# Products with V of cross attention: two bursts of two key tiles per quad in place of four bursts of one

## The diff under test

The four key tiles of a quad's products with V are made in two bursts of two tiles, at units 9 and 14 of the next quad; the products, their order and their operands are the same. The waits ahead of the first tile stay ahead of the first burst, and the signal of the last tile stays behind it, which now comes at unit 14 of the next quad in place of unit 2 of the one after.

```diff
-        PV_AT = (8, 10, 13, 2)
+        PV_AT, TILES = (9, 14), TT // 2
...
                     back = 1 if jj >= PV_AT[0] else 2
                     if jj in PV_AT and not (first and q < back) and q - back < NQUAD:
-                        pq, kt = q - back, PV_AT.index(jj)
-                        if kt == 0:
+                        pq, burst = q - back, PV_AT.index(jj)
+                        if burst == 0:
                             wait_copied(pe, b, pq * QU + QU - 1)
                             pe.wait_ge(v_in[pq % 2], (2 * b + pq // 2 + 1) * 16 * TT)
                             if not (first and pq < 1):
                                 pe.wait_ge(o_done, b * NQUAD + pq)
-                        for h in range(QUAD):
-                            last = nc.tensor.matmul(acc[32 * h:32 * h + 32], v[:, pq % 2, h, kt, :],
-                                                    pT[:, pq % 2, h, :, kt, :], start=kt == 0, stop=kt == TT - 1,
-                                                    tile_position=(0, 32 * h))
-                        if kt == TT - 1:
+                        for kt in range(burst * TILES, burst * TILES + TILES):
+                            for h in range(QUAD):
+                                last = nc.tensor.matmul(acc[32 * h:32 * h + 32], v[:, pq % 2, h, kt, :],
+                                                        pT[:, pq % 2, h, :, kt, :], start=kt == 0, stop=kt == TT - 1,
+                                                        tile_position=(0, 32 * h))
+                        if burst == TT // TILES - 1:
                             last.then_inc(pv_done, 1)
```

## What the kernel has to compute

```python
x = x + attn(layernorm(x))
Q, K, V = heads(layernorm(x), Wq, bq), heads(ctx, Wk, bk), heads(ctx, Wv, bv)   # B, 16, 512, 16
scores = einsum('bhqd,bhkd->bhqk', Q, K) / sqrt(16) + adj
scores = where(mask == 0, -inf, scores)
weights = softmax(scores, axis=-1)
out = einsum('bhqk,bhkd->bhqd', weights, V)
x = x + out.transpose(0, 2, 1, 3).reshape(b, s, E) @ Wo.T + bo
x = x + ffn(layernorm(x))
```

## Baseline

| what | before |
|---|---|
| median of three runs (lowest to highest) | 1870.53 us (1865.97 to 1879.51) |
| the profiled execution: time, span | 1870.95 us, 1869.4 us |
| TensorE busy, whole span | 1683.5 us (90%) |
| VectorE busy | 1345.8 us (72%) |
| ScalarE busy | 1032.4 us (55%) |
| score products of cross attention, first to last start | 696.2 to 1208.6 us |
| one exponential of 128x512 on ScalarE, mean | 723 ns |
| one copy of 128x512 on ScalarE, mean | 573 ns |
| one copy of 128x512 on VectorE, mean | 686 ns |
| one bias and row extreme of 128x512 on VectorE, mean | 687 ns |

### One profiled run, no edit

One profiled execution on the slowest core, in us unless ns is written; L12 is line 12 of the kernel. 1 busy time (PEld: TensorE's weight loads), 2 busy tenths in 40 slices (PEclk: granted clock), 3 DMA queues, 4 the chain that ended last, 5 costly groups with the idle time before them and its releaser, 6 DMA issues. The chain is left out here.

```text
span 1869.4 us, 39159 instructions
## 1 busy us (share of the span) xinstructions
PE 1683.5 (90%) x10116; PEld 1016.4 (54%) x10117; DVE 1345.8 (72%) x3881; ACT 1032.4 (55%) x2063; POOL 591.6 (32%) x702
## 2 busy tenths in 40 slices
PE   4885899999969979999999999968689999999998
PEld 3543455555546656665565656547545455555554
DVE  3665777777626769999999999824554487877883
ACT  1233466766735659999999999924322122222221
POOL 2011022122216421132213213046267255555541
PEclk8997799999989999999999999989789999999999
DMA  3999455555447762434433432258523233333334
GB/s 126 251 276 252 89 110 108 99 112 101 71 141 232 233 206 79 107 68 104 104 82 89 100 97 62 58 173 284 175 84 92 76 52 56 55 55 56 56 51 124
DMA packets 357199, 221.83 MB, mean 119 GB/s; under 512 B 219189, under 2 KB 332734, under 8 KB 357054
## 3 DMA queue, kind: packets, MB, share of 16 engines
q1 hardware_dynamic: 327302, 152.78, 32.1%
q0 software_dynamic: 28032, 66.61, 15.4%
q10 hardware_dynamic: 1792, 1.57, 0.4%
HBM read 142.82 MB, written 80.81 MB: 120 GB/s over the span
## 5 line engine op out<-in xcount | busy, mean ns | idle before, releaser
L747 DVE CUSTOM_DVE_ANT_0 xa_neg<-xa_sc,kx_bias 128x512 f32<-128x512 f32 x512 | 336.4, 687 | 43.6 <-PE xa_sc L702 35.1
L794 ACT ACTIVATE xa_prob<-xa_neg,xa_nmax 128x512 f32<-128x512 f32 x512 | 352.6, 723 | 11.4 <-DVE xa_nmax L747 8.4
L712 PE MATMUL xa_ptp<-k_ident,xa_prob 128*128 128x128 f32 x2048 | 312.7, 275 | 3.3 <-ACT xa_prob L794 2.0
L712 PEld LDWEIGHTS xa_ptp<-k_ident,xa_prob 128*128 128x128 f32 x2048 | 249.6, 141 | 67.2 <-issue 22.9
L1067 DVE CUSTOM_DVE_ANT_0 sa_neg<-sa_sc,kf_causal 128x128 f32<-128x128 f32 (+3 forms) x512 | 231.9, 489 | 73.3 <-PE sa_sc L989 65.3
L2012 PE MATMUL ff_hp<-xk_w,ff_xgT 128*128 x576 | 259.1, 593 | 0.0
L1102 ACT ACTIVATE sa_pT<-sa_ring 128x512 f32<-128x512 f32 (+3 forms) x512 | 201.0, 444 | 101.4 <-PE sa_ring L1028 92.8
L702 PE MATMUL xa_sc<-hx_ks,hx_qs 96*128 96x512 bf16 x512 | 197.7, 387 | 7.5 <-PEq L80 7.4
L780 ACT COPY xa_pT<-xa_ptp 128x512 f32<-128x512 f32 x320 | 183.3, 573 | 0.0
L989 PE MATMUL sa_sc<-hs_ks,hs_qs 96*128 96x128 bf16 (+3 forms) x512 | 154.4, 314 | 9.3 <-PEq L80 7.4
L2012 PEld LDWEIGHTS ff_hp<-xk_w,ff_xgT 128*128 128x128 f32 x576 | 103.9, 191 | 103.2 <-issue 103.2
(11 more groups left out here) (242 smaller groups left out, 2925.6 us busy)
## 6 DMA issues: line engine op xcount, KB each, us to landing
scratch_qkv<-ps_qkv SPq DMA_DIRECT2D x32, 384.0 KB, 3.0
scratch_parts<-ps_parts POOLq DMA_DIRECT2D x28, 384.0 KB, 3.9
scratch_parts<-pc_parts POOLq DMA_DIRECT2D x28, 384.0 KB, 2.7
ps_src<-scratch_qkv SPq DMA_DIRECT2D x64, 128.0 KB, 4.5
kx_mask<-in_mask_Bx1xSxS_ik_dram SPq DMA_DIRECT2D x8, 1024.0 KB, 7.3
rt_raw<-in_L_ffn_w_dram SPq DMA_DIRECT2D x16, 512.0 KB, 5.2
hx_qs<-scratch_parts SPq DMA_DIRECT2D x32, 192.0 KB, 2.9
hx_qs<-scratch_parts SPq DMA_DIRECT2D x96, 64.0 KB, 2.7
```

What stands on the lines that cost most here:

```text
L712: last = nc.tensor.transpose(ptp[:, i % NPT, kt * P:(kt + 1) * P], prob[:, i % NP_, kt * P:(kt + 1) * P], k["ident"][:])
L747: nc.vector.tensor_tensor_reduce(out=neg[:, j % NA], in0=sc[:, bank_of(j)], in1=bias[:, t], scale=-1.0, scalar=HUGE, op0=ALU.add, op1=ALU. ...
L794: nc.scalar.activation(prob[:, j % NP_], neg[:, j % NA], ACT.Exp, bias=nmax[:, j % NM:j % NM + 1], scale=-1.0).then_inc(prob_done, 1)
```

## Expected

ScalarE was taken to set cross attention's pace, TensorE's order deciding whether it is fed. Two 0.95 us idles a quad, less absorbed idle, left about 1.5 us, 48 us over 32 quads: 1917 us, between 1892 and 1932 us.

## Measured

The kernel now needs 3.1% more time.

The median went from 1871.28 us to 1932.28 us (four runs each): 1.031 times the time before, with a 95% interval of 1.0288 to 1.0332, so 61.0 us slower. The granted clock of TensorE is no part of it: 0.967 of full speed over the span after, 0.959 before.

A forecast was written before the change was run, and what follows sets the result against it.

The forecast's parts named there:

- sum of 48 us: Cross attention: two idles of 0.95 us a quad, less absorbed idle, leave about 1.5 us; over 32 quads 48 us.
- The chain: Cross attention, from unit j-3's exponential through a burst of two to unit j+1's: 3.88 us; with single bursts 3.03 us.
- The cover: ScalarE's work meanwhile at units 9 and 14: three exponentials and two copies, 2.9 us, so about 0.95 us idle each burst.
- today's 0.34 us of idle absorbs most of itself: ScalarE's existing 0.34 us idle a quad in cross attention offsets new waits, cutting 1.9 us to about 1.5 us.
- The way to the other side: If TensorE's work bounds cross attention, two fewer starts save 0.6 us a quad, 19 us: 1851 us; faster by over 1%: 0.04.

## Looking back

### Why the prediction was right, and by how much it fell short

It forecast 1917 us, slower by over 1% with a chance of 0.86; the kernel took 1932.28 us, 0.3 us above the upper end of the range given. The direction and the mechanism held; one term of the sum failed, the idle that it took to be absorbed. (Its sum of 48 us on the 1870.5 us of before gives 1918.5 us and not 1917; that is not what it missed by.)

- **The main cause** is that a burst of two key tiles starves ScalarE. TensorE works in order, and while it makes the products with V it makes no scores. ScalarE's idle ahead of its exponentials rose from 11.4 us in the whole stage to 70.4 us, 59.0 us more, and the kernel became 61.0 us slower.
- **The chain was sized right.** From the end of the last exponential that the burst waits for to the first one that it holds up, the prediction gave 3.88 us: to the transposes, through the burst, to the scores, to VectorE, to ScalarE. The trace after shows 3.88 us, with 1.86 us from the start of a burst to the next scores (1.85 forecast). In the kernel with half the products, whose bursts are of one tile at the same units, it took 3.02 us (3.03 by the same sum).
- **The cover was sized nearly right.** It said that ScalarE has 2.9 us of work meanwhile, three exponentials and two copies; it had 2.83 us. In the quad shown the idle was 1.05 us behind the burst of unit 9 and 0.97 us behind that of unit 14, where 0.95 us was forecast for each. Added up over the trace, with idles of every length, the 62 bursts behind which ScalarE still has exponentials to make left it idle 60.1 us, 0.97 us each; before the change there was no idle at these two places. Two idles of 0.95 us in 32 quads would be 60.8 us. That the copies matter was shown by moving the pairs to units 8 and 13, where ScalarE has three copies under the chain: 1896.06 us, 36 us less.
- **The step that failed** was "today's 0.34 us of idle absorbs most of itself", which cut 1.9 to 1.5 us a quad, some 13 us in all. The idle of before did not lie where the new waits came. Added up over the trace, 7.2 of its 11.4 us stood ahead of the exponential of unit 6, whose biased scores VectorE makes late, behind the normalization of an earlier quad (L772 here; the exponential waits 0.23 us):

```profile
910.45 0.42 DVE L772 TENSOR_TENSOR xa_o<-xa_acc,xa_rsum 128x256 f32<-128x256 f32 x1
...
910.79 0.68 DVE L747 CUSTOM_DVE_ANT_0 xa_neg<-xa_sc,kx_bias 128x512 f32<-128x512 f32 x1
...
911.51 1.34 ACT L794 ACTIVATE xa_prob<-xa_neg,xa_nmax 128x512 f32<-128x512 f32 x2 [0.23 <-DVE xa_nmax L747]
```

After the change 7.1 us still stand at that place, and as much in the kernel with half the products: nothing of it was absorbed. In one quad of the kernel after, it is an idle of 0.30 us ahead of the exponential that starts at 988.19. The profile's label for its releaser is TensorE's transposes, but by the program this exponential waits only for its own biased scores, which end at 988.07, and for transposes of eight units before, so VectorE is the likelier. Measured, the whole is 59.0 us over 32 quads, 1.84 us a quad, so 59 us and not 48.

- **The way to the other side**, that TensorE's own work bounds the stage and fewer starts save 19 us, is refuted. Its products with V did shrink, by 11 us of union (135.8 to 124.6) and not by 19, and the time rose. With half of the products left out, in bursts of one tile at the same two units, the kernel took 1878.99 us against 1872.19 before. TensorE's 64.13 us busy of 65.00 before looked like a full engine and was not the limit. The Trainium skill says of this, in the page "Perfetto Trace Analysis", section "Identifying the Most-Contended Engine", that the busy share of matmuls is no good measure of how close TensorE is to its roofline, while for ScalarE the occupancy is a fair one; the traces here agree (TensorE's matmuls 99% busy before and not the limit, ScalarE 98%, and the time follows its idle).
- **The cure confirms the cause.** With the pairs kept as they are, and the scores made four units ahead of the transposes in place of three, the kernel took 1890.52 us: 42 us back. The same edit on the single bursts gave 11 us (1860.74). Of the pairs 18 us remain; ScalarE's idles behind the bursts there are their place, 0.33 and 0.41 us in the quad looked at and 22.4 us added up over the trace. Why the single bursts gain 11 us from the same edit was not isolated.

### What to carry to other kernels

In a pipeline of in-order engines, work that is put in a lump delays everything behind it on its engine. Before lumping, add up the chain from the last result that the lump must wait for to the first one that it holds up, and compare it with the work that the bounding engine has queued meanwhile: the lead in units, and which jobs of its own lie in just those units. Of idle that is there already, ask what it waits for before counting it as absorbed; idle with another cause stays.

### What was not expected of the hardware

In ScalarE's records, two instructions of which the second waits for nothing overlap by about 0.1 us: a pair of exponentials of 0.72 us each takes 1.34 us. With half of the products left out, the pair of exponentials behind a burst took 1.55 us, 0.21 us longer, of which 0.11 us is idle between the records and the rest is the lost overlap. What the lost overlap costs the whole stage was not isolated.

A burst of two tiles held TensorE 1.86 us, not twice the 1.00 us of a burst of one; the prediction had 1.85 us. The eight matmul records of a single burst last 0.59 us each, 4.7 us in sum, within 1.06 us; sixteen fit in 1.92 us. So the second tile of a pair costs 0.86 us. The Trainium skill ("TensorE: Matmul & The Clock Gate", section "Part 3: Packing small matmuls — row/col tiling") tells that matmuls on different 32-wide tiles of the array run at the same time; the records here agree, the four heads standing in four of them and their records overlapping.
